# Layer 1 of a four-layer kernel: 32 columns instead of 8 in the GRU scan's recurrent products, and all expert-tile products placed between the candidate and the new state

**Trace summary.** The page is one execution under the profiler, slowest core; times in us unless marked ns, Lnnn a source line. Parts: engine busy times, 40 slices in busy tenths (PEclk is TensorE's granted clock), DMA queues, the critical chain, the costliest instruction groups (busy, mean ns, idle before and its releaser), DMA issues. The chain is left out here.

```text
span 6042.4 us, 207375 instructions
## 1 busy us (share of the span) xinstructions
PE 5046.0 (84%) x84926; PEld 4254.2 (70%) x84934; DVE 2507.1 (41%) x13890; ACT 1592.6 (26%) x9158; POOL 609.9 (10%) x593
## 2 busy tenths in 40 slices
PE   6774578999999999959999826995799999999566
PEld 6773157888888888858888614663689888889233
DVE  1115844443444443413444422223555555555211
ACT  2221322322223322212222101110244444444111
POOL 0000000011011011120000030003100000000154
PEclk9999655665657765677999958997555555555688
DMA  0000011233233233350000012222100000000143
GB/s 33 2 2 16 0 46 40 101 113 102 98 102 122 99 120 102 123 188 2 2 2 2 10 53 62 63 78 77 44 4 4 4 4 4 4 4 4 57 92 74
DMA packets 140977, 311.41 MB, mean 52 GB/s; under 512 B 17508, under 2 KB 109956, under 8 KB 124506
## 3 DMA queue, kind: packets, MB, share of 16 engines
q0 software_dynamic: 41856, 188.63, 9.9%
q1 hardware_dynamic: 93128, 104.96, 5.6%
q10 hardware_dynamic: 5138, 5.25, 0.2%
HBM read 238.61 MB, written 63.71 MB: 50 GB/s over the span
## 5 line engine op out<-in xcount | busy, mean ns | idle before, releaser
L319 PE MATMUL l_ifg<-l_hi,l_wp 128*128 128x8 f16 x12288 | 561.6, 169 | 38.5 <-issue 35.5
L319 PE MATMUL l_ifg<-l_lo,l_wp 128*128 128x8 f16 x12288 | 565.1, 169 | 1.7
L319 PEld LDWEIGHTS l_ifg<-l_hi,l_wp 128*128 128x128 f16 x12288 | 452.3, 105 | 137.1 <-DVE l_hi L408 95.6
L1002 PE MATMUL l_ps_h<-l_rowsT,l_wbuf 128*128 128x128 f32 x1920 | 468.7, 383 | 19.6 <-issue 15.2
L319 PEld LDWEIGHTS l_ifg<-l_lo,l_wp 128*128 128x128 f16 x12288 | 460.5, 105 | 3.1 <-DVE l_lo L413 3.0
L1012 PE MATMUL l_ps_y<-l_wbuf,l_hid 128*128 128x256 f32 x960 | 415.7, 549 | 0.0
L1002 PEld LDWEIGHTS l_ps_h<-l_rowsT,l_wbuf 128*128 128x128 f32 x1920 | 376.9, 268 | 35.4 <-issue 18.1
L362 ACT ACTIVATE l_s_if<-l_ifg 128x16 f32<-128x16 f32 x1024 | 187.4, 183 | 701.7 <-PE l_ifg L319 640.0
L1292 DVE TENSOR_TENSOR l_rh_hi<-l_r,l_ring 128x16 f16<-128x16 f32 x512 | 89.5, 175 | 592.6 <-ACT l_r L1117 590.0
L397 DVE TENSOR_TENSOR l_fc<-l_s_if,l_cell 128x8 f32<-128x8 f32 x1024 | 170.6, 167 | 391.8 <-ACT l_s_if L362 391.8
L298 PE MATMUL l_ifg<-x_T,l_wx 128*128 (+1 forms) x792 | 302.3, 487 | 21.9 <-DVE l_wx L382 21.9
(11 more groups left out here) (397 smaller groups left out, 11727.6 us busy)
## 6 DMA issues: line engine op xcount, KB each, us to landing
l2e_w<-in_L_ffn_W_dram SPq DMA_DIRECT2D x21, 1024.0 KB, 13.6
l_rows<-l_expert_in SPq DMA_DIRECT2D x120, 128.0 KB
l_expert_out<-l_y SPq DMA_DIRECT2D x120, 128.0 KB, 1.7
l3e_w<-in_L_ffn_w_dram SPq DMA_DIRECT2D x48, 256.0 KB, 3.1
expert_in<-l2r_zeros SPq DMA_DIRECT2D x1, 5124.0 KB
l2e_rows<-expert_in SPq DMA_DIRECT2D x7, 732.0 KB
expert_out<-l2e_y ACTq DMA_DIRECT2D x7, 732.0 KB
x_T<-in_xT_dram SPq DMA_DIRECT2D x1, 4096.0 KB, 12.8
```

Source lines behind the costliest of these rows:

```text
L319: last = nc.tensor.matmul(sums(p, g, m)[:, at:at + B], wp[:, part, k, cols(g, m)], state[j][:, k], start=False, stop=True, skip_group_chec ...
L1002: last = nc.tensor.matmul(h_ps[c % 2][:, 0:P], wbuf[m % 3][:, k * H + c * P:k * H + (c + 1) * P], rowsT[:, m % 2, k, :], start=(k == 0), s ...
```

**Old kernel.**

- median of 3 runs: 6057.39 us (6026.96 to 6062.5)
- profiled execution, its own time and its span: 6044.29 us, 6042.4 us
- PE busy, share of the span: 5046.0 us, 84%
- PE weight loads: 4254.2 us, 70%
- DVE, ACT, POOL busy: 41%, 26%, 10%
- mean granted TensorE clock: 0.713
- layer 1's recurrent products: first start at 800.8 us, last start at 2536.1 us
- 8-column product in layer 1, median duration: 168 ns

**Reference program.**

```python
def step(h, xs):                                  # layer 1's scan, batch 8, 256 features
    xzt, xrt, xht = xs
    z = jax.nn.sigmoid(xzt + h @ U_z + vz)
    r = jax.nn.sigmoid(xrt + h @ U_r + vr)
    hh = jnp.tanh(xht + r * h @ U + vh)
    h_new = (1.0 - z) * h + z * hh
    return (h_new, h_new)
...
for e in range(E):                                # layer 1's experts: D 256, H 512, E 8, top 2
    h = jax.nn.relu(xs @ W1[e] + b1[e])
    ye = h @ W2[e] + b2[e]
    m = (e_sorted == e)[:, None].astype(xs.dtype)
    y = y + m * ye
```

**Modification.** The four f16 state tiles become 32 columns wide (8 hold the state, the other 24 stay zero), and every recurrent product streams up to 32 columns, into the 24 columns of the sums behind its own, to which it adds zero; near the end of a 128-column half it streams what is left. The tile items of the even positions (between z's products and the candidate's) move to the odd positions, between the candidate's products and the next state. The work in the routing positions is placed as before.

```diff
--- before.py
+++ after.py
@@ -708,6 +708,7 @@
     NTILE = PAIRS + E - 1
     ROWS = NTILE * P
     THIRD = 32
+    WIDE = 4 * B
     AT_W2, AT_B1, AT_B2, WIDTH = KC * H, KC * H + HC * D, KC * H + HC * D + HC, KC * H + HC * D + HC + D
     FIRST = 2 * 22
     POS = 2 * SLOT
@@ -732,7 +733,7 @@
     late = {}
     credit, done = 0.0, 0
     for pos in range(FIRST, FIRST + POS):
-        credit += total / SLOT * (0.22 if pos % 2 == 0 else 0.78)
+        credit += total / SLOT * (0.0 if pos % 2 == 0 else 1.0)
         credit -= sum(COST[i[0]] for i in fixed.get(pos % POS, ()))
         while done < len(stream) and (credit >= COST[stream[done][0]] or pos == FIRST + POS - 1):
             late.setdefault(pos, []).append(stream[done])
@@ -783,7 +784,8 @@
         v3, sel = sb("v3", [3 * THIRD, NG, D], BF16), sb("sel", [3 * THIRD, STEPS, B], BF16)
         r, z, zc, hh = (sb(n, [P, KC, B]) for n in ("r", "z", "zc", "hh"))
         rh, kept, fresh = (sb(n, [P, KC, B]) for n in ("rh", "kept", "fresh"))
-        hi, lo, rh_hi, rh_lo = (sb(n, [P, KC, B], F16) for n in ("hi", "lo", "rh_hi", "rh_lo"))
+        hi_w, lo_w, rh_hi_w, rh_lo_w = (sb(n, [P, KC, WIDE], F16) for n in ("hi", "lo", "rh_hi", "rh_lo"))
+        hi, lo, rh_hi, rh_lo = (t[:, :, 0:B] for t in (hi_w, lo_w, rh_hi_w, rh_lo_w))
 
         wg, zeros = sb("wg", [P, KC, E]), sb("zeros", [P, D])
         below, ones = sb("below", [P, P]), sb("ones", [P, P])
@@ -940,8 +942,12 @@
                                      start=first, stop=False, skip_group_check=True)
 
             def recur(g, p, at, state):
+
+
+                n = min(WIDE, COLS - at)
                 for m in range(KC):
-                    last = recurrent(nc, sums(g, p)[:, m, at:at + B], up[g], slice(m * P, (m + 1) * P), state)
+                    last = recurrent(nc, sums(g, p)[:, m, at:at + n], up[g], slice(m * P, (m + 1) * P),
+                                     state[:, :, 0:n])
                 return last
 
             def misc_free(g, *item):
@@ -1058,17 +1064,17 @@
                     p, at = q // STEPS % 2, q % STEPS * B
                     if q < T:
                         pe.wait_ge(hi_ready, q + 1)
-                        recur(0, p, at, hi)
+                        recur(0, p, at, hi_w)
                         pe.wait_ge(lo_ready, q + 1)
-                        recur(0, p, at, lo).then_inc(r_pre, 1)
-                        recur(1, p, at, hi)
-                        recur(1, p, at, lo).then_inc(z_pre, 1)
+                        recur(0, p, at, lo_w).then_inc(r_pre, 1)
+                        recur(1, p, at, hi_w)
+                        recur(1, p, at, lo_w).then_inc(z_pre, 1)
                     ffn(slot, 2 * s)
                     if q < T:
                         pe.wait_ge(rh_hi_ready, q + 1)
-                        recur(2, p, at, rh_hi)
+                        recur(2, p, at, rh_hi_w)
                         pe.wait_ge(rh_lo_ready, q + 1)
-                        recur(2, p, at, rh_lo).then_inc(hh_pre, 1)
+                        recur(2, p, at, rh_lo_w).then_inc(hh_pre, 1)
                     ffn(slot, 2 * s + 1)
                     half = q // STEPS + 1
                     if half < T // STEPS:
@@ -1277,8 +1283,10 @@
             for g in range(NG):
                 split_weights(nc, ch, u[:, g], col[:, 2:3], up[g], split)
             nc.vector.memset(ring[:, 1, :, COLS - B:], 0.0).then_inc(h_ready, 1)
-            nc.vector.memset(hi[:], 0.0).then_inc(hi_ready, 1)
-            nc.vector.memset(lo[:], 0.0).then_inc(lo_ready, 1)
+            for t in (rh_hi_w, rh_lo_w):
+                nc.vector.memset(t[:], 0.0)
+            nc.vector.memset(hi_w[:], 0.0).then_inc(hi_ready, 1)
+            nc.vector.memset(lo_w[:], 0.0).then_inc(lo_ready, 1)
             dve.wait_ge(consts, 5)
             for slot in range(NCH + 2):
                 for s in range(SLOT):
@@ -1289,10 +1297,10 @@
                         this = ring[:, p, :, s1 * B:(s1 + 1) * B]
                         dve.wait_ge(h_ready, q + 1)
                         dve.wait_ge(r_done, q + 1)
-                        nc.vector.tensor_tensor(rh_hi[:], r[:], prev, ALU.mult).then_inc(rh_hi_ready, 1)
+                        nc.vector.tensor_tensor(rh_hi, r[:], prev, ALU.mult).then_inc(rh_hi_ready, 1)
                         nc.vector.tensor_tensor(rh[:], r[:], prev, ALU.mult).then_inc(rh_done, 1)
                         dve.wait_ge(rh_done, q + 1)
-                        nc.vector.tensor_tensor(rh_lo[:], rh[:], rh_hi[:], ALU.subtract).then_inc(rh_lo_ready, 1)
+                        nc.vector.tensor_tensor(rh_lo, rh[:], rh_hi, ALU.subtract).then_inc(rh_lo_ready, 1)
                     ffn(slot, 2 * s)
                     if q < T:
                         dve.wait_ge(zc_done, q + 1)
@@ -1300,10 +1308,10 @@
                         dve.wait_ge(hh_done, q + 1)
                         nc.vector.tensor_tensor(fresh[:], z[:], hh[:], ALU.mult).then_inc(fresh_done, 1)
                         dve.wait_ge(fresh_done, q + 1)
-                        nc.vector.tensor_tensor(hi[:], kept[:], fresh[:], ALU.add).then_inc(hi_ready, 1)
+                        nc.vector.tensor_tensor(hi, kept[:], fresh[:], ALU.add).then_inc(hi_ready, 1)
                         nc.vector.tensor_tensor(this, kept[:], fresh[:], ALU.add).then_inc(h_ready, 1)
                         dve.wait_ge(h_ready, q + 2)
-                        nc.vector.tensor_tensor(lo[:], this, hi[:], ALU.subtract).then_inc(lo_ready, 1)
+                        nc.vector.tensor_tensor(lo, this, hi, ALU.subtract).then_inc(lo_ready, 1)
                         if s1 == STEPS - 1:
                             at = s // STEPS * COLS
                             nc.vector.tensor_copy(stage[slot % 2][:, :, at:at + COLS],
```

**Forecast.** The prediction took TensorE to bound layer 1's slots 1 to 7. Steps of 1.22 + 0.43 + 1.45 = 3.1 us, 0.4 less than now, times 448 save 179 us, giving 5880 us, range 5780 to 6000.

**Effect.** Faster: a run takes 3.7% less time than it did.

The kernel after took 5819.87 us (median of 4 runs, 5817.27 to 5821.42), the kernel before 6044.54 us (median of 4 runs). The ratio is 0.9629, 95% interval 0.9599 to 0.9659: 225 us less. One of the kernel before's runs beside the first three experiments, 6087.35 us, fell in the slower of the two states that executions show; it is in their median of 6021.32 us and not in their ratios.

A forecast was written before the change was run, and what follows sets the result against it.

The forecast's parts named there:

- TensorE bounds the slots with tile work: Layer 1's scan, slots 1 to 7: TensorE busy 124.3 of 130 us at a granted clock of 0.64.
- The wide products cost hardly more: Scan's small products, 48 per step: four times the columns at 27 ns each, the pace they have now.
- The clock rises to 0.9 or above: Layer 1, slots 1 to 7: TensorE's granted clock rises from about 0.65 to 0.9 or above.
- The step becomes 1.22 us up to the first candidate product: Layer 1, slots 1 to 7: 1.22 + 0.43 + 1.45 = 3.1 us per step, 0.4 less than now.
- The move opens a gap of 0.21 us before the candidate's products: Between the first r product and the first candidate product: 0.21 us idle of 1.22 us, as slot 0 shows.
- The way to the other side: Layer 1's clock stays near 0.65: step 3.75 us, time 6170 us; chance 0.09 for slower by over 1%.

The follow-up runs named there:

- the first three experiments: Against the kernel after: 32 columns without moving the tile items, 5766.99 us; the move with 8 columns, 6157.35 us; both parts with 16 columns, 5885.28 us.

**Why the prediction was right.**

The main cause of the gain is the granted clock of TensorE in layer 1's slots with tile work, which the wider products of the scan raised from 0.64 to 0.96 (the stretch 1190 to 2230 us). With the 32 columns alone the kernel took 5761.45 us against 6030.39 for the kernel before beside it, ratio 0.9546; with the move of the tile items alone it was slower, 6157.35 against 6021.32 us. The change as a whole gave 225 us, where 177 had been predicted. Slot 0 below is the first 64 of the scan's 512 steps, which have no tile work.

Point by point:

- *TensorE bounds the slots with tile work.* Right: it was busy for 1002.6 of 1040 us before. When its clock rose, the 448 steps went from 3.50 to 3.02 us.
- *The wide products cost hardly more.* Right. Eight products of 32 columns start 0.20 us after the eight before them at the high level (1604.69 to 1604.89 us), 25 ns each, and eight of 8 columns take the same 0.20 us there (1602.07 to 1602.27 us in the same trace). At the low level, in slot 0, eight start within 0.21 us in the median with 8 and with 32 columns. What is left is the end of the last product, 176 instead of 168 ns in the median; slot 0's step, where nothing else changed, went from 2.59 to 2.63 us. The Trainium skill, "TensorE: Matmul & The Clock Gate", section "Wait — 56ns, not 53.3ns?", has it that products never start less than about 25 ns apart, and that 32 columns at the full clock are at that pace though the array needs 13.3 ns for them. The trace agrees, with 25 ns.
- *The clock rises to 0.9 or above.* Right: 0.96. That the columns are the cause is shown by the series 8, 16, 32 with everything else equal, the tile items moved in all three: 0.58, 0.83, 0.96. Of the 447 whole steps of these slots 59, 286 and 389 lay wholly at the high level, with a median of 2.79, 2.80 and 2.80 us; in the kernel before it was 129. The direction followed from the prediction's rows, its size did not: a stretch of mostly 8-column products at 0.53 and one with long products at 1.00 do not say how many columns are enough. Sixteen gave 0.83, and the same 32 left slot 0 at 0.53, so that 32 reached 0.9 was in part luck. The kernel before was 96% busy at a clock of 0.64: PE's busy share counts instructions in flight, and an 8-column product is in flight for 168 ns, though eight of them start within 0.21 us. The same page of the Trainium skill, section "What's actually happening", describes the low level as the default, which activity releases. The trace agrees, with the addition that the busy share in the profile is not that activity: it was 96% at a clock of 0.64.
- *The step becomes 1.22 us up to the first candidate product, 0.43 us for the candidate's products and 1.45 us for the long products behind them: 3.1 us.* It became 3.02, by errors that partly cancel: in the mean of the 448 steps the three parts took 1.18, 0.51 and 1.33 us. The first, read in slot 0, was 0.04 us too large. There the second half of r's products starts 0.30 us after the first, because it waits for `lo`; where long products cover that wait it is 0.20 us in the median. The second was 0.08 us too small: 0.43 is 16 products at 27 ns, but the candidate's second half starts 0.30 us after the first, because it waits for `rh_lo`. The third was 0.12 us too large, the main error. Together the step was put 0.08 us too high, and 0.08 us times 448 is 36 us of the 48 that were missing. The rest lies outside the forecast stretch: in the two profiled executions 7 us less in the last tiles and 9 us less in layer 2's scan, which the change does not touch, against 7 us more before and behind them. Why these differ stays open.
- *The move opens a gap of 0.21 us before the candidate's products.* Right: with both parts TensorE stood idle for `rh_hi`, the f16 product that they start from, 406 times and 84.0 us in all, 0.21 us each. But the prediction took the gap as given and did not ask what the step would be without it. With the 32 columns alone the step is 2.90 us instead of 3.02. In one set of runs both parts took 5823.33 us and the 32 columns alone 5761.45: the second half of the change took back 62 of some 269 us. The two traces show the wait of TensorE's weight loads for `rh_hi` at 145.4 us in 499 waits with the move and 70.3 us in 211 without it.
- *The way to the other side.* The clock staying low was the right fear. The price for that case was put at a step of 3.75 us, and 6170 us against 6057. The move with 8 columns took 3.79 us per step ((2669.9 - 803.4 - 64 x 2.6) / 448), and 6157.35 us against 6021.32. That the numbers are so near is in part luck: the forecast kept the clock at 0.65 and charged the gap alone, while the clock fell to 0.58.

**What to carry to other kernels.**

Where a stage mixes short products with long ones and its granted clock lies between the two levels, try more columns in the short products, up to a width at which they still start as fast as before (32 here, one quarter of them used), into sums that can bear an added zero: the gain here was in the long products. Look for such a stage by the granted clock of its windows, and not by the busy share. Price each half of a change by itself: filler work that sits in a wait is worth keeping there even where the engine seems full, and a higher clock was worth nothing in a stage whose chain waits for other engines (slot 0, the steps without tile work: with 64 columns the clock was 0.89 instead of 0.52, and the step 2.68 us instead of 2.63).

**What the runs showed of the hardware that was not expected.**

The mean clock followed the columns by degrees, and not alike in every stage: slot 0, with gaps in each step, stayed at 0.52 with 32 columns and went to 0.89 with 64. Zeros are streamed like anything else: the added 24 columns hold only zeros and raised the clock all the same.

The clock row is not to be trusted at the start of a trace. Layer 0's scan is the same in both kernels and took the same time, but the page of the kernel before gave it 9 tenths and that of the kernel after 5 (the first line is before, the second after; the products lie from 26 to 517 us, the first slices):

```profile
PEclk9999655665657765677999958997555555555688
```

```profile
PEclk6555565999999999879999569995555555555688
```

Its 8-column products took 168 ns in the median in both traces, and its input projections (L170) 491 ns in the mean in both. In the trace of the kernel before the first clock event stands at 588 us. So the mean clock of the whole kernel (0.713 before, 0.74 after) says little here; runs of the kernel after within 0.1% of each other had 0.74 and 0.787. It was left aside, and the clocks of the stretches in layer 1 were compared instead.
